# One running sum on GpSimd in place of pairwise sums for the softmax denominators of the first layer

## The chip, the cores and the metric

The kernel runs on one core of a Trainium2 chip. The metric is the device time of one execution in microseconds; of a set of runs the median counts. The engines are TensorE (PE; its weight loads have a row of their own, PEld), VectorE (DVE), ScalarE (ACT) and GpSimd (POOL). SyncE (SP) issues most of the DMAs.

## The reference, cut to what matters

Four layers are added one after the other to `x` (16 batches, 256 channels, 512 positions). Only the first one is touched, an attention with 8 heads of 32 whose keys, queries and values are one projection:

```
xt = transpose(x); qh = heads(xt @ Wq.T)
logits = (scale * qh @ qh.T * cmask + (1 - cmask) * NEG) * rmask
attn = softmax(logits, axis=-1)
x = x + transpose(concat(attn @ qh) @ Wo.T)
```

The other three (a causal convolution, a GRU over time, a second attention) come later in the program and stay as they are. The softmax needs, for every head and query, the sum of the exponentials over 512 keys: the denominator.

## The kernel before, in words

The first layer, `l0_part`, is one software pipeline of all engines. Step `s` does the attention of batch `s`, the row maxima of batch `s+1` and the projections of batches `s+1` and `s+2`. A step has 16 slots. A pair of slots is a segment (`seg = slot // 2`), which is one tile of 128 keys for a group of four heads; segments 0 to 3 are the first group, 4 to 7 the second. The half `hp = slot % 2` is one pair of the four heads. There is no scheduler: every engine runs a list written by hand, and semaphores order the lists against each other.

In a slot PE makes `products`: the mask rows (L660), a maximum tile of batch `s+1` (L668) and the scores (L674). ACT takes the exponential of the scores (L483) into `probs`, DVE reduces the maximum tile (L593). Score and maximum tiles, and the tasks of a slot, take turns in three pairs of PSUM banks (`Ring`), so the maximum tile of a slot goes into the banks that the exponential of the slot before must have read, and without a task between them the scores of a slot go into those that the reduction two slots earlier must have read. In even slots PE adds `weighted_sums` of the segment before (L687, semaphore `o_done`). Tasks have slots of their own (`AT`): projections `q1` in slot 3 and `q0` in slot 11 (L716), transposes `v1`, `v0` in slots 5 and 13 (L723), maxima turned in slots 1 (`mtb`) and 10 (`mta`, L730), the output in slot 15 (L740). The output of a step ends it.

`probs` holds four segments of two tiles. The denominators are made in two stages. POOL adds the tile of each odd segment to that of the even one before (L407, `add_tiles`, eight additions of 128 x 1024 a step). PE multiplies each sum by a matrix of ones (L706, `denominators`) in slots 5, 9, 13 and slot 1 of the next step, two sets to a group of heads. ACT copies the result out (L473, slots 2 and 10). In the last step POOL adds nothing, and PE multiplies every tile with ones (L701).

From there the denominators go through DRAM. SP stores them (L322), reads them back as `den_c` (L352), DVE inverts them (L615, `reciprocal`, slot 5), SP stores the result (L357), and loads it spread over partitions (L328); DVE scales the context with it (L620, `SCALE`, slots 9 and 12). SP's list is in order: behind the first spread load stand the load of the residual (L365), the load of `x` for batch `s+2` (L311), which the projection `q0` of the same step reads, and the mask (L314).

After the last maximum tile of each half, in slots 7 and 15, DVE splits the maxima into three bf16 parts, five small instructions (L539 to L547). `mta` and `mtb` wait for that.

Of the kernel before, what the change touches and what calls it, by code (L numbers as in the profile page):

```python
# [25 lines left out]
ALU = mybir.AluOpType  # L26
# [11 lines left out]
QW = 32  # L38
GH = 4
LAST = B - 1  # L40
# [7 lines left out]
def wait(eng, sem, value):  # L48

    if not (isinstance(value, int) and value <= 0):  # L50
        eng.wait_ge(sem, value)
# [183 lines left out]
def l0_part(nc, g):  # L235
# [1 line left out]
    scale = 1.0 / math.sqrt(D0)  # L237
    SLOTS = 16

    AT = {"mtb": 1, "q1": 3, "v1": 5, "mta": 10, "q0": 11, "v0": 13, "out": 15, "reciprocal": 5, "sums": 10}  # L240
    SCALE = (9, 12)
    SEGS = 8
    NPART = 4
    with ExitStack() as ctx:
# [64 lines left out]
        def _(sp):  # L309
# [73 lines left out]

            pipeline(sp, step, LAST + 1)

        @block.gpsimd
        def _(pool):
            pool.memset(g.x1[:, :, :, 0:PAD], 0.0).then_inc(pad_set, 1)

            def set_masks(half, kind, b):  # L390

                count = b
                if not isinstance(b, int):
                    count = pool.snap(pool.to_reg(b))
                wait(pool, ready[kind], count)
                if not isinstance(b, int):
                    b = pool.snap(pool.to_reg(count + 0))
                pool.tensor_copy(spread[:, half, :, :, 3:4],
                                 g.condT[:, :, bass.ds(b, 1)].rearrange("p k (o u) -> p k o u", u=1).broadcast_to([P, TC, GH, 1]))\
                    .then_inc(masks_set[half], 1)  # L400

            def add_tiles(s, n, hp):

                first, second = 2 * (2 * n % 4) + hp, 2 * ((2 * n + 1) % 4) + hp
                wait(pool, taken["st"], 16 * s + 2 * (2 * n + 1) + hp + 1)
                wait(pool, o_done, SEGS * s + 2 * n + 1)
                pool.tensor_tensor(probs[:, first, :, :], probs[:, first, :, :], probs[:, second, :, :], ALU.add).then_inc(added, 1)  # L407

            def step(s, par):
                if active(s, 1):  # L410
                    set_masks(0, "mta", s + 1)
                    set_masks(1, "mtb", s + 1)
                if active(s, 0) and not (isinstance(s, int) and s == LAST):
                    for n in range(SEGS // 2):
                        for hp in range(2):
                            add_tiles(s, n, hp)

            pool.wait_ge(spread_set, 1)
            pipeline(pool, step, LAST + 1)

        @block.scalar
        def _(act):
# [45 lines left out]

            def evac_den(s, grp):

                wait(act, d_done, SEGS // 2 * s + 2 * (grp + 1))
                wait(act, den_stored, 16 * (2 * s + grp))
                act.activation(den_sb[:, :], d_ps[:, :], ACT.Copy).then_inc(d_taken, 1)  # L473

            def step(s, par):
                for slot in range(SLOTS):
                    seg, hp = slot // 2, slot % 2
                    if active(s, 0):


                        wait(act, d_done, SEGS // 2 * s + seg // 2 - 1)
                        wait(act, ready["st"], 16 * s + slot + 1)
                        act.activation(probs[:, 2 * (seg % 4) + hp, :, :], tasks.bank_of("st", slot)[:, :, :], ACT.Exp, scale=scale)\  # L483
                           .then_inc(taken["st"], 1)
                    if isinstance(s, int) and s in (0, 1):
                        load_gru_weights(SLOTS * s + slot)
                    if isinstance(s, int) and s == LAST and slot in (3, 5, 7, 11):
                        load_gru_biases((3, 5, 7, 11).index(slot))
                    if slot == 1 and active(s, -1):
                        evac_sums(s - 1, 1 - par, 1)  # L490
                    if slot == 2 and active(s, -1) and not (isinstance(s, int) and s > LAST):
                        evac_den(s - 1, 1)
                    if slot == AT["mtb"] and active(s, 0):
                        evac_max(1, "mtb", s)
                    if slot == AT["q1"] and active(s, 1):
                        evac_q(1, "q1", s + 1)
                    if slot == AT["v1"] and active(s, 1):
                        evac_v(1, "v1", s + 1, 1 - par)
                    if slot == AT["mta"] and active(s, 1):
                        evac_max(0, "mta", s + 1)  # L500
                    if slot == AT["sums"] - 1 and active(s, 0):
                        evac_sums(s, par, 0)
                    if slot == AT["sums"] and active(s, 0) and not (isinstance(s, int) and s == LAST):
                        evac_den(s, 0)
                    if slot == AT["q0"] and active(s, 2):
                        evac_q(0, "q0", s + 2)
                    if slot == AT["v0"] and active(s, 2):
                        evac_v(0, "v0", s + 2, par)
                    if slot == AT["out"] and active(s, -1):
                        wait(act, ready["out"], s)  # L510

                        act.activation(g.x1[:, :, bass.ds(s - 1, 1), PAD:],
                                       tasks.bank_of("out")[:, :, :].rearrange("p i (k o c) -> p (i k) o c", k=2, o=1), ACT.Copy)\
                           .then_inc(taken["out"], 1)
# [7 lines left out]
        def _(dve):  # L522
# [49 lines left out]
            def invert_last(grp):  # L572


                dve.wait_ge(d_done, SEGS // 2 * LAST + 2 * (grp + 1))
                dve.wait_ge(den_stored, 16 * 2 * LAST)
                wait(dve, ctx_ready, 2 * LAST + grp if grp else 0)
                dve.reciprocal(den_sb[:, :], d_ps[:, :]).then_inc(d_taken, 1)
# [6 lines left out]
            def step(s, par):  # L585
                for slot in range(SLOTS):
# [18 lines left out]
                               .then_inc(kq_done[idx], 1)  # L605
                    if isinstance(s, int) and (s, slot) in ((LAST, 10), (LAST + 1, 2)):
                        invert_last(s - LAST)
                    if isinstance(s, int) and (s, slot) in ((LAST, 13), (LAST + 1, 2)):
                        scale_last(s - LAST)
                    if isinstance(s, int) and s > LAST:  # L610
                        conv_early(SLOTS * (s - LAST) + slot)
# [19 lines left out]
        def _(pe):  # L631
# [56 lines left out]
                                     probs[:, 2 * (seg % 4) + j // 2, j % 2, :], start=(kt == 0), stop=(kt == TC - 1))  # L688
                last.then_inc(o_done, 1)

            def denominators(s, n):

                grp = n // 2
                if n % 2 == 0:
                    wait(pe, d_taken, 2 * s + grp)
                if isinstance(s, int) and s == LAST:

                    wait(pe, taken["st"], 16 * s + 4 * n + 4)
                    for seg in (2 * n, 2 * n + 1):
                        for j in range(GH):  # L700
                            last = pe.matmul(d_ps[QW * j:QW * j + QW, :], ones[:, :], probs[:, 2 * (seg % 4) + j // 2, j % 2, :],  # L701
                                             start=(seg % 4 == 0), stop=(seg % 4 == 3))
                else:
                    wait(pe, added, SEGS * s + 2 * n + 2)
                    for j in range(GH):
                        last = pe.matmul(d_ps[QW * j:QW * j + QW, :], ones[:, :], probs[:, 2 * (2 * n % 4) + j // 2, j % 2, :],  # L706
                                         start=(n % 2 == 0), stop=(n % 2 == 1))
                last.then_inc(d_done, 1)

            def task(s, par, n, kind):  # L710
# [35 lines left out]
            def step(s, par):  # L746
                for slot in range(SLOTS):

                    products(s, par, slot)
                    if isinstance(s, int) and s == -1:  # L750

                        keep_busy(pe, g, o_ps, 2)
                    if isinstance(s, int) and s > LAST and slot == AT["out"]:
                        pe.wait_ge(o_taken, 2 * B)
                        keep_busy(pe, g, o_ps, 20)
                    for n, (_, kind, idx, off, per) in tasks.at(slot):
                        if kind not in ("st", "max") and active(s, off):
                            tasks.free(pe, s, n)
                            task(s, par, n, kind)
                    seg = slot // 2 - 1  # L760
                    if slot % 2 == 0 and seg >= 0 and active(s, 0):
                        weighted_sums(s, par, seg)
                    if slot % 2 == 0 and seg < 0 and active(s, -1):
                        weighted_sums(s - 1, 1 - par, SEGS - 1)
                    if slot % 4 == 1 and slot > 1 and active(s, 0):
                        denominators(s, (slot - 5) // 4)
                    if slot == 1 and active(s, -1):
                        denominators(s - 1, SEGS // 2 - 1)

            pipeline(pe, step, LAST + 1)  # L770

# [1046 lines left out]
```

## Time and profile before

| | |
|---|---|
| median of 3 runs | 2804.09 us (2798.7 to 2814.0) |
| the profiled execution | 2816.45 us, of which 2814.6 us are the span from first to last instruction |
| busy over the span | PE 2633.3 us (94%), DVE 2097.5 (75%), ACT 1348.0 (48%), POOL 914.2 (32%) |
| first layer | from about 20 to about 775 us; steady steps repeat every 43.7 us |
| denominators in steady steps | 15 x 4 sets of PE multiplications, 120 additions on POOL |

Busy shares are means over stages with different limits, and a busy PE is not PE at its peak. The steady step that is read below begins at 312.23 us (slot 0) and ends at 355.94 us.

### The profile page before, as it was taken

Reading aid. Unit: us, or ns where it says so; the run is one execution under the profiler, and the core shown is the slowest. Engines: PE = TensorE matmul, PEld = TensorE weight load, DVE = VectorE, ACT = ScalarE, POOL = GpSimd, SP = SyncE. Lnnn points to the kernel's source line nnn. Section 1 sums busy time; section 2 is a strip of 40 time slices with the busy share of each in tenths; the row PEclk is TensorE's granted clock in tenths of the full one; section 3 lists DMA queues with packets and bytes.
Section 4 is the critical chain, followed back from the end, with each engine's and each line's share of the span. In section 5 each row is a group of like instructions: output and inputs, shape, how many; then the busy total and the mean of one; then the engine's idle time right before and its main releaser. Section 6 shows DMA issues by size and latency. Waiting matters only on the chain. (4 is left out here: it accounts for less than half of the span.)

```text
span 2814.6 us, 108219 instructions
## 1 busy us (share of the span) xinstructions
PE 2633.3 (94%) x46966; PEld 1503.7 (53%) x46966; DVE 2097.5 (75%) x4263; ACT 1348.0 (48%) x2344; POOL 914.2 (32%) x830
## 2 busy tenths in 40 slices
PE   8999999999989999999999999997999999999986
PEld 4333333333379898989999898983222222222221
DVE  5766666666788887888888887755777777777785
ACT  2555555555322222222322222211888787887876
POOL 1444444444022222222222222111244344344333
PEclk9999999999799999999999999998999999999999
DMA  2310111101100000000000000004344444544532
GB/s 66 94 55 28 54 37 46 55 28 43 27 14 0 0 0 0 0 0 0 0 0 0 0 0 0 0 5 108 74 107 116 107 106 112 114 104 112 115 91 52
DMA packets 120897, 132.05 MB, mean 47 GB/s; under 512 B 31800, under 2 KB 84944, under 8 KB 120674
## 3 DMA queue, kind: packets, MB, share of 16 engines
q1 hardware_dynamic: 114942, 123.12, 17.1%
q10 hardware_dynamic: 5760, 6.56, 0.8%
q8 instruction: 94, 1.54, 0.2%
q14 instruction: 101, 0.83, 0.1%
HBM read 85.29 MB, written 44.30 MB: 46 GB/s over the span
## 5 line engine op out<-in xcount | busy, mean ns | idle before, releaser
L912 PE MATMUL exp_ps<-region,gru_hT 128*16 128x128 f32 x16384 | 498.5, 274 | 39.3 <-DVE gru_hT L1039 7.8
L1582 DVE TENSOR_REDUCE x<-exp_ps 128x2 f32<-128x1024 f32 x352 | 426.0, 1221 | 104.8 <-PE exp_ps L1693 104.3
L912 PEld LDWEIGHTS exp_ps<-region,gru_hT 128*16 128x16 f32 x16384 | 428.3, 103 | 107.8 <-DVE gru_hT L1039 107.8
L845 POOL TENSOR_TENSOR xT<-xT,gru_hT 128x64 f32<-128x64 f32 x256 | 181.0, 707 | 824.6 <-DVE gru_hT L1039 815.6
L1508 ACT ACTIVATE region<-exp_ps,x 128x1024 f32<-128x1024 f32 x336 | 370.2, 1110 | 72.8 <-PE exp_ps L1664 72.8
L407 POOL TENSOR_TENSOR l_probs<-l_probs 128x1024 f32<-128x1024 f32 x120 | 281.1, 2349 | 297.7 <-ACT l_probs L483 220.1
L958 ACT ACTIVATE gru_r<-exp_ps 128x128 f32<-128x128 f32 x256 | 70.9, 277 | 588.1 <-PE exp_ps L912 588.1
L593 DVE TENSOR_REDUCE l_maxes<-exp_ps 128x2 f32<-128x1024 f32 x176 | 214.9, 1221 | 132.8 <-PE exp_ps L668 132.7
L997 DVE SCALAR_TENSOR_TENSOR xT<-x,condT,xT 128x512 f32<-128x512 f32 x420 | 311.0, 781 | 0.0
L897 PE MATMUL exp_ps<-region,gru_x_st 128*32 128x128 f32 x8192 | 272.1, 274 | 11.4 <-POOL gru_x_st L863 11.4
L1677 PE MATMUL bank<-region,x 128*17 128x512 f32 x2048 | 271.5, 602 | 6.7 <-ACT region L1508 3.6
L912 PE MATMUL bank<-region,gru_hT 128*16 128x128 f32 (+1 forms) x8192 | 270.5, 273 | 0.0
L483 ACT ACTIVATE l_probs<-exp_ps 128x1024 f32<-128x1024 f32 x160 | 163.7, 1023 | 194.6 <-PE exp_ps L674 193.7
L897 PEld LDWEIGHTS exp_ps<-region,gru_x_st 128*32 128x32 f32 x8192 | 230.2, 110 | 11.7 <-issue 11.7
L912 PEld LDWEIGHTS bank<-region,gru_hT 128*16 128x16 f32 (+1 forms) x8192 | 227.2, 104 | 0.0
L1508 ACT ACTIVATE region<-bank,x 128x1024 f32<-128x1024 f32 x176 | 195.9, 1113 | 57.8 <-PE bank L1664 57.8
L1582 DVE TENSOR_REDUCE x<-bank 128x2 f32<-128x1024 f32 x160 | 194.5, 1216 | 38.8 <-PE bank L1693 38.0
L668 PE MATMUL exp_ps<-l_kq 32*128 32x512 f32 x704 | 198.4, 639 | 3.2 <-DVE l_maxes L593 1.9
L674 PE MATMUL exp_ps<-l_kq 32*128 32x512 f32 x640 | 178.6, 635 | 0.0
L962 ACT ACTIVATE gru_n<-bank 128x128 f32<-128x128 f32 x256 | 70.9, 277 | 210.7 <-DVE bank L1021 210.7
L1017 DVE TENSOR_TENSOR gru_m<-exp_ps,gru_r 128x128 f32<-128x128 f32 x256 | 74.7, 292 | 121.2 <-PE exp_ps L912 121.2
L1664 PEld LDWEIGHTS exp_ps<-region 55*128 55x128 f16 x672 | 32.2, 93 | 241.0 <-issue 165.2
(182 smaller groups left out, 4240.7 us busy)
## 6 DMA issues: line engine op xcount, KB each, us to landing
region<-key_query_scratch SPq DMA_DIRECT2D x128, 192.0 KB
key_query_scratch<-x SPq DMA_DIRECT2D x48, 256.0 KB, 2.5
key_query_scratch<-region SPq DMA_DIRECT2D x48, 256.0 KB, 2.5
region<-in_x SPq DMA_DIRECT2D x16, 512.0 KB, 4.8
l_xres<-in_x SPq DMA_DIRECT2D x16, 512.0 KB, 4.0
x_scratch<-x SPq DMA_DIRECT2D x16, 512.0 KB, 2.8
l_rden<-rden_scratch SPq DMA_DIRECT2D x120, 64.0 KB, 2.1
l_rden<-rden_scratch SPq DMA_DIRECT2D x240, 32.0 KB, 1.8
```

What stands on the lines that cost most here:

```text
L407: pool.tensor_tensor(probs[:, first, :, :], probs[:, first, :, :], probs[:, second, :, :], ALU.add).then_inc(added, 1)
L483: act.activation(probs[:, 2 * (seg % 4) + hp, :, :], tasks.bank_of("st", slot)[:, :, :], ACT.Exp, scale=scale)\
L593: dve.tensor_reduce(maxes[:, half, qt, 2 * hp:2 * hp + 2], tasks.bank_of("max", slot)[:, :, :], AX_X, ALU.max)\
L668: last = pe.matmul(tasks.bank(at["max"])[:, i, :], kq[rows, 1 - par, half, qt * P:qt * P + P], kq[rows, 1 - par, half, :], start=True, sto ...
L674: last = pe.matmul(tasks.bank(at["st"])[:, i, :], kq[rows, par, grp, kt * P:kt * P + P], kq[rows, par, grp, :], start=False, stop=True)
L845: pool.tensor_tensor(dst, dst, hT[:, q, :, HALF:QW], ALU.add).then_inc(added, 1)
L897: last = pe.matmul(out[QW * j:QW * j + QW, 0:P], x_st[:, par, k, :, :], group_of(wi[:, k, gate, :], j), start=False, stop=True, skip_group ...
L912: last = pe.matmul(out[QW * j:QW * j + rows, cols], hT[:, p, k, state], group_of(wh[:, k, gate, :], j), start=False, stop=True, skip_group ...
L997: dve.scalar_tensor_tensor(out=acc, in0=src, scalar=g.condT[:, tt, tap:tap + 1], in1=acc, op0=ALU.mult, op1=ALU.add).then_inc(conv_done, 1)
L1508: act.activation(probs[:, 2 * (seg % 2) + hp, :, :], pairs[ring.place[2 * slot]][:, :, :], ACT.Exp, scale=factors[:, 2:3])\
L1582: dve.tensor_reduce(maxes[:, half, qt, head % HH:head % HH + 2], pairs[ring.place[2 * slot + 1]][:, :, :], AX_X, ALU.max).then_inc(taken[" ...
L1677: last = pe.matmul(o_ps[QW * j:QW * j + VW, :], v_sb[:, par, kt, GH * grp + j, :], probs[:, 2 * (seg % 2) + j // 2, j % 2, :], start=(kt = ...
```

## The change

POOL keeps a running sum: within a group of four segments it adds the tile of segment 0 to that of segment 1, that to segment 2, that to segment 3. That is three additions for each head pair and group, twelve a step. Each addition waits for the weighted sums of its own segment, since it overwrites that segment's tile. PE multiplies the last tile alone with ones: one set to a group, in slot 11 and in slot 3 of the next step. An exponential now waits for the addition that reads the tile it overwrites, or for the denominators where it is the last tile. The copies out move to slots 12 and 4, the reciprocal to slot 7, the scalings to slots 11 and 13. The last step keeps its way, with its second half of the scaling one slot later.

```diff
-    AT = {"mtb": 1, "q1": 3, "v1": 5, "mta": 10, "q0": 11, "v0": 13, "out": 15, "reciprocal": 5, "sums": 10}
-    SCALE = (9, 12)
+    AT = {"mtb": 1, "q1": 3, "v1": 5, "mta": 10, "q0": 11, "v0": 13, "out": 15, "reciprocal": 7, "sums": 10}
+    SCALE = (11, 13)
...
+        def sums_made(s, seg, hp):
+
+            return 12 * s + 6 * (seg // 4) + 2 * (seg % 4 - 1) + hp + 1
...
-            def add_tiles(s, n, hp):
-
-                first, second = 2 * (2 * n % 4) + hp, 2 * ((2 * n + 1) % 4) + hp
-                wait(pool, taken["st"], 16 * s + 2 * (2 * n + 1) + hp + 1)
-                wait(pool, o_done, SEGS * s + 2 * n + 1)
-                pool.tensor_tensor(probs[:, first, :, :], probs[:, first, :, :], probs[:, second, :, :], ALU.add).then_inc(added, 1)
+            def add_tiles(s, seg, hp):
+
+                own, before = 2 * (seg % 4) + hp, 2 * (seg % 4 - 1) + hp
+                wait(pool, o_done, SEGS * s + seg + 1)
+                if seg % 4 > 1:
+                    wait(pool, added, sums_made(s, seg - 1, hp))
+                pool.tensor_tensor(probs[:, own, :, :], probs[:, own, :, :], probs[:, before, :, :], ALU.add).then_inc(added, 1)
...
-                    for n in range(SEGS // 2):
-                        for hp in range(2):
-                            add_tiles(s, n, hp)
+                    for seg in range(SEGS):
+                        for hp in range(2 if seg % 4 else 0):
+                            add_tiles(s, seg, hp)
...
-                        wait(act, d_done, SEGS // 2 * s + seg // 2 - 1)
+                        if s == LAST and seg >= 4:
+                            wait(act, d_done, 2 * s + seg // 2 - 1)
+                        elif seg % 4 == 3:
+                            wait(act, d_done, 2 * s + seg // 4)
+                        else:
+                            wait(act, added, sums_made(s if seg >= 4 else s - 1, (seg + 4) % 8 + 1, hp))
...
-                    if slot % 4 == 1 and slot > 1 and active(s, 0):
-                        denominators(s, (slot - 5) // 4)
-                    if slot == 1 and active(s, -1):
-                        denominators(s - 1, SEGS // 2 - 1)
+                    if slot == 3 and active(s, -1) and s <= LAST:
+                        denominators(s - 1, 1)
+                    if slot == 11 and active(s, 0) and s != LAST:
+                        denominators(s, 0)
```

PE's list before, from the projection in slot 3 of a steady step to the denominators in slot 5 (L716 `q1`, L687 weighted sums, L723 `v1`, L706 ones):

```order
L716 MATMUL exp_ps<-region,l_wq 128x512 x2
L660 MATMUL exp_ps<-l_max_rows,l_key_rows 128x512 x2
L668 MATMUL bank<-l_kq 128x512 x2
L674 MATMUL exp_ps<-l_kq 128x512 x2
L687 MATMUL bank<-l_probs,l_v 32x512 x4
L660 MATMUL exp_ps<-l_max_rows,l_key_rows 128x512 x2
L668 MATMUL exp_ps<-l_kq 128x512 x2
L674 MATMUL exp_ps<-l_kq 128x512 x2
L723 MATMUL bank<-ident,region 128x128 x4
L706 MATMUL bank<-l_probs,l_ones 32x512 x4
```

The same stretch now (lines moved by about ten: L727 `q1`, L706 ones, L670, L678 and L684 products, L697 weighted sums, L734 `v1`):

```order
L727 MATMUL exp_ps<-region,l_wq 128x512 x2
L706 MATMUL bank<-l_probs,l_ones 32x512 x4
L670 MATMUL exp_ps<-l_max_rows,l_key_rows 128x512 x2
L678 MATMUL bank<-l_kq 128x512 x2
L684 MATMUL exp_ps<-l_kq 128x512 x2
L697 MATMUL bank<-l_probs,l_v 32x512 x4
L670 MATMUL exp_ps<-l_max_rows,l_key_rows 128x512 x2
L678 MATMUL exp_ps<-l_kq 128x512 x2
L684 MATMUL exp_ps<-l_kq 128x512 x2
L734 MATMUL bank<-ident,region 128x128 x4
```

The set of ones that stood behind `v1` is gone, and one stands behind the projection; slot 11 has the same form.

DVE's list before, from slot 5 to slot 8 of a steady step (L593 reductions, L615 the reciprocal, L539 to L547 the split):

```order
L615 RECIPROCAL l_den_c<-l_den_c 128x32
L593 TENSOR_REDUCE l_maxes<-exp_ps 128x2 x2
L539 CAST l_max_spread<-l_maxes 128x16
L541 TENSOR_TENSOR l_max_rest<-l_maxes,l_max_spread 128x16
L543 CAST l_max_spread<-l_max_rest 128x16
L545 TENSOR_TENSOR l_max_rest<-l_max_rest,l_max_spread 128x16
L547 CAST l_max_spread<-l_max_rest 128x16
L593 TENSOR_REDUCE l_maxes<-bank 128x2
```

The same now (L603 reductions, L549 to L557 the split, L625 the reciprocal):

```order
L603 TENSOR_REDUCE l_maxes<-exp_ps 128x2 x3
L549 CAST l_max_spread<-l_maxes 128x16
L551 TENSOR_TENSOR l_max_rest<-l_maxes,l_max_spread 128x16
L553 CAST l_max_spread<-l_max_rest 128x16
L555 TENSOR_TENSOR l_max_rest<-l_max_rest,l_max_spread 128x16
L557 CAST l_max_spread<-l_max_rest 128x16
L625 RECIPROCAL l_den_c<-l_den_c 128x32
L603 TENSOR_REDUCE l_maxes<-bank 128x2
```

The reciprocal has moved from ahead of two reductions and the split to behind them.

## Rows read from the trace of the kernel before

**Rows 1.** Stretches: length, busy us (instructions) of each engine, clock, DMA share, GB/s.

```profile
200.00:400.00 200.00, 194.42 (x1386) 69.17 (x1388) 139.25 (x146) 102.00 (x123) 89.92 (x47) 1.00 0.15 47
```

**Rows 2.** The page's groups: the additions; busy us, mean ns, idle before, releaser.

```profile
L407 POOL TENSOR_TENSOR l_probs<-l_probs 128x1024 f32<-128x1024 f32 x120 | 281.1, 2349 | 297.7 <-ACT l_probs L483 220.1
```

**Rows 3.** Timeline: start us, duration us, engine; ends of slots 1, 5, 9, 13.

```profile
317.06 0.09 PEld L660 LDWEIGHTS bank<-l_max_rows,l_key_rows 4*128 4x128 bf16 x2 [0.84 <-ACT l_probs L483]
...
326.10 1.23 DVE L593 TENSOR_REDUCE l_maxes<-exp_ps 128x2 f32<-128x1024 f32 x1 [0.17 <-PE exp_ps L668]
...
327.58 0.70 PE L668 MATMUL exp_ps<-l_kq 32*128 32x512 f32 x2
...
335.91 1.06 PE L706 MATMUL bank<-l_probs,l_ones 128*32 128x512 f32 x8
...
336.90 0.09 PEld L660 LDWEIGHTS bank<-l_max_rows,l_key_rows 4*128 4x128 bf16 x2 [0.84 <-DVE l_maxes L593]
...
337.20 0.70 PE L668 MATMUL exp_ps<-l_kq 32*128 32x512 f32 x2
...
346.10 0.67 DVE L620 TENSOR_TENSOR l_ctx<-l_ctx,l_rden 128x512 f32<-128x512 f32 x1
...
346.70 1.21 DVE L593 TENSOR_REDUCE l_maxes<-bank 128x2 f32<-128x1024 f32 x1
...
347.97 0.70 PE L668 MATMUL bank<-l_kq 32*128 32x512 f32 x2
```

**Rows 4.** Timeline, PE: the projections in slots 3 and 11, what follows.

```profile
320.57 1.98 PE L716 MATMUL exp_ps<-region,l_wq 128*128 128x512 f32 x4
322.49 0.39 PE L660 MATMUL exp_ps<-l_max_rows,l_key_rows 4*128 4x512 bf16 x2
...
340.82 1.98 PE L716 MATMUL exp_ps<-region,l_wq 128*128 128x512 f32 x4
```

**Rows 5.** The split's first line (ns min/median/max), then the timeline around it.

```profile
L539 DVE CAST l_max_spread<-l_maxes x32: 202/2371/2377, 35.7 to 702.1; 128x16 bf16<-128x16 f32 x32
...
330.04 4.72 POOL L407 TENSOR_TENSOR l_probs<-l_probs 128x1024 f32<-128x1024 f32 x2 [5.79 <-ACT l_probs L483]
...
332.45 2.37 DVE L539 CAST l_max_spread<-l_maxes 128x16 bf16<-128x16 f32 x1
...
333.55 1.06 PE L687 MATMUL bank<-l_probs,l_v 128*32 128x512 f32 x8
...
334.85 0.18 DVE L541 TENSOR_TENSOR l_max_rest<-l_maxes,l_max_spread 128x16 f32<-128x16 f32 x1
...
335.53 0.20 DVE L547 CAST l_max_spread<-l_max_rest 128x16 bf16<-128x16 f32 x1
335.61 1.22 DVE L593 TENSOR_REDUCE l_maxes<-bank 128x2 f32<-128x1024 f32 x1
...
338.61 1.06 PE L687 MATMUL bank<-l_probs,l_v 128*32 128x512 f32 x8
...
339.85 4.65 POOL L407 TENSOR_TENSOR l_probs<-l_probs 128x1024 f32<-128x1024 f32 x2 [5.09 <-PE bank L687]
```

**Rows 6.** Timeline, DVE and SP's queue: reciprocal to the load of `x`; then L311's landing.

```profile
327.24 0.34 DVE L615 RECIPROCAL l_den_c<-l_den_c 128x32 f32<-128x32 f32 x1
327.61 0.34 SPq L357 DMA_DIRECT2D rden_scratch<-l_den_c  x1
329.27 1.71 SPq L328 DMA_DIRECT2D l_rden<-rden_scratch  x4
...
331.55 0.41 SPq L311 DMA_DIRECT2D region<-in_x  x1
...
DMA to landing us min/median/max: 3.5/4.8/6.6
```

**Rows 7.** Stretches in a later layer, as in Rows 1: an idle PE, then work.

```profile
1947.30:1949.80 2.50, 0.01 (x1) 0.04 (x2) 2.50 (x4) 0.00 (x0) 0.00 (x0) 1.00 0.60 209
1949.80:1958.00 8.20, 8.06 (x23) 2.50 (x24) 6.38 (x7) 1.64 (x2) 4.68 (x4) 0.58 0.02 3
```

More of the change, by code:

```diff
@@ L412, in step @@
                     set_masks(1, "mtb", s + 1)
-                if active(s, 0) and not (isinstance(s, int) and s == LAST):
-                    for n in range(SEGS // 2):
-                        for hp in range(2):
-                            add_tiles(s, n, hp)
+                if active(s, 0) and s != LAST:
+                    for seg in range(SEGS):
+                        for hp in range(2 if seg % 4 else 0):
+                            add_tiles(s, seg, hp)
             pool.wait_ge(spread_set, 1)
@@ L469, in evac_den @@
             def evac_den(s, grp):
-                wait(act, d_done, SEGS // 2 * s + 2 * (grp + 1))
+                wait(act, d_done, 2 * s + grp + 1)
                 wait(act, den_stored, 16 * (2 * s + grp))
@@ L490, in step @@
                         evac_sums(s - 1, 1 - par, 1)
-                    if slot == 2 and active(s, -1) and not (isinstance(s, int) and s > LAST):
+                    if slot == 4 and active(s, -1) and s <= LAST:
                         evac_den(s - 1, 1)
@@ L502, in step @@
                         evac_sums(s, par, 0)
-                    if slot == AT["sums"] and active(s, 0) and not (isinstance(s, int) and s == LAST):
+                    if slot == 12 and active(s, 0) and s != LAST:
                         evac_den(s, 0)
@@ L572, in invert_last @@
             def invert_last(grp):
-                dve.wait_ge(d_done, SEGS // 2 * LAST + 2 * (grp + 1))
+                dve.wait_ge(d_done, 2 * LAST + 2 * (grp + 1))
                 dve.wait_ge(den_stored, 16 * 2 * LAST)
@@ L607, in step @@
                         invert_last(s - LAST)
-                    if isinstance(s, int) and (s, slot) in ((LAST, 13), (LAST + 1, 2)):
+                    if isinstance(s, int) and (s, slot) in ((LAST, 14), (LAST + 1, 2)):
                         scale_last(s - LAST)
@@ L689, in weighted_sums, with denominators, denominators_last @@
                 last.then_inc(o_done, 1)
-            def denominators(s, n):
+            def denominators(s, grp):
+                wait(pe, added, sums_made(s, 4 * grp + 3, 1))
+                wait(pe, d_taken, 2 * s + grp)
+                for j in range(GH):
+                    last = pe.matmul(d_ps[QW * j:QW * j + QW, :], ones[:, :], probs[:, 6 + j // 2, j % 2, :], start=True, stop=True)
+                last.then_inc(d_done, 1)
+            def denominators_last(n):
                 grp = n // 2
                 if n % 2 == 0:
[L695 to L704, printed above, removed]
+                    pe.wait_ge(d_taken, 2 * LAST + grp)
+                pe.wait_ge(taken["st"], 16 * LAST + 4 * n + 4)
+                for seg in (2 * n, 2 * n + 1):
                     for j in range(GH):
-                        last = pe.matmul(d_ps[QW * j:QW * j + QW, :], ones[:, :], probs[:, 2 * (2 * n % 4) + j // 2, j % 2, :],
-                                         start=(n % 2 == 0), stop=(n % 2 == 1))
+                        last = pe.matmul(d_ps[QW * j:QW * j + QW, :], ones[:, :], probs[:, 2 * (seg % 4) + j // 2, j % 2, :],
+                                         start=(seg % 4 == 0), stop=(seg % 4 == 3))
                 last.then_inc(d_done, 1)
@@ L764, in step @@
                         weighted_sums(s - 1, 1 - par, SEGS - 1)
-                    if slot % 4 == 1 and slot > 1 and active(s, 0):
-                        denominators(s, (slot - 5) // 4)
-                    if slot == 1 and active(s, -1):
-                        denominators(s - 1, SEGS // 2 - 1)
+                    if slot == 3 and active(s, -1) and s <= LAST:
+                        denominators(s - 1, 1)
+                    if slot == 11 and active(s, 0) and s != LAST:
+                        denominators(s, 0)
+                    if slot % 4 == 1 and slot > 1 and s == LAST:
+                        denominators_last((slot - 5) // 4)
+                    if slot == 1 and s == LAST + 1:
+                        denominators_last(3)
             pipeline(pe, step, LAST + 1)
```

## The prediction, made before the changed kernel ran

> **What bounds the kernel now.** I read the stretches first, since only the first layer changes: in its steady part PE is busy for 194 of 200 us at the full clock of 2.4 GHz, and POOL for 90 [rows 1]. POOL has the room for four more additions a step: each takes 2.35 us [rows 2], twelve are 28.2 us in a step of 43.7. But a busy PE is no proof that a PE instruction taken away is time gained, so I read next, in the timeline of one step, what released PE at the end of each slot that holds a set of ones. A set moves the work behind it by 1.0 us where PE is the limit: L706 starts at 335.91, the next weight load at 336.90 [rows 3]. In slots 1 and 9 that next load was released by others. After slot 1 it starts when ACT has read the scores; after slot 9 when DVE has done a reduction, that of slot 8 [rows 3]. These sets lie in a bubble. The other reading is the order in which DVE, POOL and SP's queue work around slots 7 and 8, where the change is tight.
>
> **Sets that go (slots 1, 5, 9, 13).** Slots 1 and 9 give nothing, for the reason just told. After slot 5 the maximum tile (L668) starts at 327.58; the reduction that frees its banks ends at 326.10 + 1.23 = 327.33, so some 0.2 us are gained. After slot 13 it starts at 347.97, held by a reduction that began at 346.70 behind a scaling (346.10); the scaling moves away, and I give it 0.3 [rows 3]. That is -0.5 us a step, x 15 = **-7.5 us**. The far bound is that all thirty sets saved count in full: -30.
>
> **Sets that stay (slots 3 and 11).** They now stand behind a projection of 1.98 us, where PE is the limit: the next slot's L660 starts at 322.49, just before the projection (320.57 + 1.98) has ended [rows 4], with no gap that could take the set in. Each costs its full 1.0 us. Slot 3 has a projection in 14 of the steps concerned, slot 11 in 14: **+28 us**. The waits for the additions are met: those of segment 7 start after slot 0 and are done 4.7 us later, in slot 2; those of segment 3 end by slot 11. The same holds for the exponentials that wait for additions: each tile's reader has ended at least a slot before.
>
> **POOL against the split.** L539 takes 0.20 us at the shortest and 2.37 in the median [rows 5]: it begins when an addition has just begun and ends 0.06 us after that one's end (330.04 + 4.72 = 334.76; 332.45 + 2.37 = 334.82). So a DVE instruction of this kind stands still while POOL adds. The other four of the split escape this today, since POOL then has nothing until 339.85, and run from 334.85 to 335.73. Now the additions of segment 2 start where that pair starts, and those of segment 3 wait for the weighted sums of slot 8, which end at 333.55 + 1.06 = 334.61. From PE's end to POOL's start takes 0.18 (338.61 + 1.06 = 339.67; 339.85) [rows 5]. So two more additions begin at 334.8, just as L539 ends, and run until 339.5. The remaining four get through one in a gap or not at all, and end near 340.2 in place of 335.73. This is 4.5 us, and DVE's reduction of slot 8 waits behind it; its banks are those that PE waits for ahead of slot 10, where it has no slack today. 15 steps: **+67.5 us**. The bounds are 0 (the chain holds the way once it has it), 2.2 (one addition's length) and 4.7 (two). I take 4.5 since two additions are queued and every step of the chain leaves a gap. The split in slot 15 keeps what it has: segment 7's additions come only after the next slot 0.
>
> **The reciprocal and SP's queue.** The reciprocal (0.34) now stands between the split and that reduction. It takes the cover that L706 had in slot 9, and I give it 0.2 x 14 = **+3**. The larger matter is who waits for it. The load of `x` is issued 4.31 us after the reciprocal starts (327.24 to 331.55), since store and spread load stand ahead in SP's queue, and lands 4.8 later: 336.35. The projection `q0` that reads it starts at 340.82, so there are 4.5 us to spare [rows 4, 6]. Put behind the split, the reciprocal starts at 335.61, 8.4 later, and `x` lands at 344.7, where `q0` would be ready at 341.0: 3.7 us late. What POOL does to the split moves both alike. This is so in the 13 steps that have reciprocal and load: **+48 us**; with the shortest and longest landing, 3.5 and 6.6 [rows 6], 31 to 72.
>
> **The second scaling.** It stands in slot 13 and meets an addition of segment 5 that runs; the reduction of slot 14 is late by that, and the output waits for its banks. I take 0.5 x 14 = **+7**; between 0 and 1.7 (2.35 less 0.67) a step.
>
> **The clock.** PE would now be idle for some 5.4 us ahead of slot 10 and up to 3.7 ahead of `q0`. In a later layer, 2.5 us without PE work were followed by 8.2 us at a mean granted clock of 0.58 [rows 7]: 0.84 of that, 6.9 us, at 1.2 GHz, 3.4 us lost. After the first idle time the slower slots 10 and 11 hide within the 3.7 us for which `q0` waits anyway; what outlasts it counts. Between 0 and 3.4 I take 2.0, x 13 = **+26**.
>
> **The sum.** -7.5 + 28 + 67.5 + 3 + 48 + 7 + 26 = +172 us. Against the profiled execution's 2816.45 that is 2988.5; the median of the runs lies 12.4 us below that execution, so I forecast 2976. ACT's copies in slots 4 and 12, POOL's masks and the last step I cost at nothing: ACT is busy for 102 of 200 us [rows 1], the masks that POOL sets behind the additions are wanted only in slot 10, and the last step has no additions. Were ACT's cover gone, the next exponential would wait for a copy.
>
> **Rivals.**
> 1. POOL does not hold the split: DVE gets through ahead of the third addition. For it speaks that the two starts lie within 0.1 us; against it that five instructions would have to win. Then 2976 - 67.5 = 2909, and 2883 if the clock stays up as well.
> 2. `x` is not late, because it lands in 3.5 us and PE is slower anyway: 2976 - 48 = 2928, and up to 2946 if the clock's fall is then not hidden (1.4 x 13 more).
> 3. Neither: only the sets, the reciprocal and the scaling remain: 2804 - 7.5 + 28 + 3 + 7 = 2835.
> 4. The clock falls in both idle times of every step and both are paid in full: 6.8 in place of 2.0, x 13 = 62 more, 3038. The Trainium skill has this as a rule (TensorE: Matmul & The Clock Gate, HAM oscillation — how this bites in real kernels): a loop in which PE waits once a tile between bursts starts each burst at the lower clock. By that rule every step pays; the rows show falls after single idle times only, so I give it less.
> 5. Faster: PE is the limit throughout, all thirty sets count, and the moved ones cost no more than where they stood: 2804 - 30 = 2774. It decides for this if PE follows at once wherever L706 stood; the releases by ACT and DVE after slots 1 and 9 speak against it, and it needs POOL and the load to cost nothing too.
>
> **How the numbers follow.** The forecast as summed, 2935 to 3015, has 0.58; the first rival 0.14, the second 0.07, the third 0.06, the fourth 0.08, faster 0.05, and 0.02 remain for gains and losses that cancel. The likeliest is 2976. The range leaves out the third, the faster and most of the fourth: 2880 to 3025. A change of 0.5% (14 us) is about what a measurement of this kernel can tell from none. Faster by more 0.05, within it 0.02, slower by more 0.93.
>
> **What would show it.** In the changed profile: steps of 53 to 57 us in place of 43.7; twelve additions a step, those of segments 2 and 3 back to back; one or two instructions of the split behind L549 at 2.3 us; the weight loads of slot 10 released by DVE after some 5 us; `q0` released by the DMA of `x`; the granted clock under 1.00 in the steady part. If the last four instructions of the split stay at 0.2 us, the POOL step is wrong; if `q0` follows slot 11's products at once, the load step is. If steps get shorter than 43.7 us, the reading of the bubbles is.

## The result

The changed kernel takes 2951.61 us in the median of 4 runs (2948.02 to 2958.14), against 2803.8 for the kernel before, measured again beside it: a ratio of 1.0525, interval 1.049 to 1.056. It is 148 us slower. The forecast was 2976, range 2880 to 3025, slower by 172.

The page of after, the changed kernel, busy time over the span of 2946.2 us:

```profile
PE 2634.3 (89%) x46726; PEld 1508.0 (51%) x46726; DVE 2163.5 (73%) x4263; ACT 1348.1 (46%) x2344; POOL 1053.7 (36%) x890
```

PE has 240 records less and is busy no less, and POOL 60 additions more. The stretch that answers to [rows 1]:

```profile
200.00:400.00 200.00, 161.17 (x1070) 57.36 (x1066) 127.93 (x117) 83.87 (x100) 110.86 (x55) 0.92 0.09 29
```

PE is busy for 161 of 200 us in place of 194, at a mean clock of 0.92 in place of 1.00. Where that idle time lies is told by the waits of the layer (who waited for whom: us in total, times, longest us):

```profile
PEld bank L670 <- DVE l_maxes L603: 75.8, 13, 5.9
...
PE exp_ps L727 <- DMA region<-in_x: 21.0, 12, 2.4
```

The first row is PE ahead of slot 10, the second the projection of slot 11. The timeline around slot 8 of one step (start us, us, engine) shows what DVE did before the first:

```profile
444.93 2.18 DVE L549 CAST l_max_spread<-l_maxes 128x16 bf16<-128x16 f32 x1
...
446.03 1.07 PE L697 MATMUL bank<-l_probs,l_v 128*32 128x512 f32 x8
...
447.15 0.19 DVE L551 TENSOR_TENSOR l_max_rest<-l_maxes,l_max_spread 128x16 f32<-128x16 f32 x1
447.21 4.64 POOL L412 TENSOR_TENSOR l_probs<-l_probs 128x1024 f32<-128x1024 f32 x2 [0.15 <-PE bank L697]
...
447.37 2.24 DVE L553 CAST l_max_spread<-l_max_rest 128x16 bf16<-128x16 f32 x1
...
449.64 2.25 DVE L555 TENSOR_TENSOR l_max_rest<-l_max_rest,l_max_spread 128x16 f32<-128x16 f32 x1
451.92 0.20 DVE L557 CAST l_max_spread<-l_max_rest 128x16 bf16<-128x16 f32 x1
452.01 0.34 DVE L625 RECIPROCAL l_den_c<-l_den_c 128x32 f32<-128x32 f32 x1
452.27 1.16 DVE L603 TENSOR_REDUCE l_maxes<-bank 128x2 f32<-128x1024 f32 x1
...
453.48 0.10 PEld L670 LDWEIGHTS bank<-l_max_rows,l_key_rows 4*128 4x128 bf16 x2 [5.85 <-DVE l_maxes L603]
```

The additions of segment 3 start 0.15 us after the weighted sums, and two more instructions of the split now take 2.24 us where [rows 5] have 0.2: one for each addition. L551 slips in ahead. Then come the reciprocal, the reduction, and PE, which has waited for 5.85 us since its last weight load. A little later in the same step stand the load of `x`, the projection that waits for it, and the clock between them (the last two rows are stretches, as in [rows 1]):

```profile
452.38 0.34 SPq L357 DMA_DIRECT2D rden_scratch<-l_den_c  x1
453.82 1.71 SPq L328 DMA_DIRECT2D l_rden<-rden_scratch  x4
...
456.10 0.41 SPq L311 DMA_DIRECT2D region<-in_x  x1
...
461.41 3.27 PE L727 MATMUL exp_ps<-region,l_wq 128*128 128x512 f32 x4 [1.87 <-DMA region<-in_x]
...
448.50:453.50 5.00, 0.01 (x4) 0.02 (x4) 4.93 (x6) 1.51 (x2) 3.35 (x2) 0.82 0.03 7
453.50:458.50 5.00, 5.00 (x26) 1.64 (x30) 2.28 (x2) 1.51 (x2) 0.00 (x0) 0.50 0.56 145
```

The queue is as in [rows 6], but later in the step: from the projection in slot 3 to the reciprocal it was 6.7 us (320.57 to 327.24), and is 19.7 now (432.32 to 452.01). After 5 us without work PE runs slot 10 at 1.2 GHz (granted clock 0.50), and still comes 1.87 us too early for `x`. After that second wait the projection takes 3.27 us in place of 1.98.

The next table has the mean distance from the start of each exponential to that of the next one, over steps 1 to 13 (us). What delays the products of a slot shows in the row of the slot before. Slots that are left out agree within 0.1.

| slot | before | after | difference | what stands there |
|---|---|---|---|---|
| 3 | 3.05 | 4.05 | +1.00 | set of ones behind the projection |
| 5 | 2.72 | 2.45 | -0.27 | set gone |
| 9 | 2.37 | 7.27 | +4.90 | wait for the reduction behind the split, then products at half clock |
| 10 | 2.54 | 3.55 | +1.01 | half clock |
| 11 | 3.06 | 6.68 | +3.62 | set of ones, wait for `x`, half clock |
| 13 | 2.83 | 2.48 | -0.35 | set and scaling gone |
| 15 | 5.67 | 6.08 | +0.41 | output waits for a reduction |
| step | 43.83 | 54.14 | +10.31 | 13 steps: 134 us; steps 0 and 14: +7.7 and +6.7 |

That is 148 us for the steps. The two profiled executions differ by 131.6 only: the layer's last step, which the change hardly touches, took 49.4 us before and 40.2 after, and what follows it took 7.4 us less. The last section comes back to that.

### The profile page after: what moved, and what is told of

Read it like the earlier page. It is cut to its first block and busy times, and to the rows that moved or that the text cites. A ratio compares the mean times of both kernels' runs of the same rounds, so it can differ in the third digit from the quotient of the medians.

```text
span 2946.2 us, 107799 instructions
## 1 busy us (share of the span) xinstructions
PE 2634.3 (89%) x46726; PEld 1508.0 (51%) x46726; DVE 2163.5 (73%) x4263; ACT 1348.1 (46%) x2344; POOL 1053.7 (36%) x890
## 5 line engine op out<-in xcount | busy, mean ns | idle before, releaser
L412 POOL TENSOR_TENSOR l_probs<-l_probs 128x1024 f32<-128x1024 f32 x180 | 423.2, 2372 | 376.6 <-PE bank L697 372.3
L603 DVE TENSOR_REDUCE l_maxes<-exp_ps 128x2 f32<-128x1024 f32 x176 | 215.0, 1221 | 172.8 <-PE exp_ps L678 171.2
L678 PE MATMUL exp_ps<-l_kq 32*128 32x512 f32 x704 | 215.8, 691 | 3.2 <-DVE l_maxes L603 1.9
L493 ACT ACTIVATE l_probs<-bank 128x1024 f32<-128x1024 f32 x96 | 98.2, 1023 | 198.5 <-PE bank L684 197.3
L684 PE MATMUL exp_ps<-l_kq 32*128 32x512 f32 x640 | 174.8, 623 | 0.0
```

Source lines behind the costliest of these rows:

```text
L412: pool.tensor_tensor(probs[:, own, :, :], probs[:, own, :, :], probs[:, before, :, :], ALU.add).then_inc(added, 1)
L603: dve.tensor_reduce(maxes[:, half, qt, 2 * hp:2 * hp + 2], tasks.bank_of("max", slot)[:, :, :], AX_X, ALU.max)\
L678: last = pe.matmul(tasks.bank(at["max"])[:, i, :], kq[rows, 1 - par, half, qt * P:qt * P + P], kq[rows, 1 - par, half, :], start=True, sto ...
L684: last = pe.matmul(tasks.bank(at["st"])[:, i, :], kq[rows, par, grp, kt * P:kt * P + P], kq[rows, par, grp, :], start=False, stop=True)
```

## The experiments

Seven edits take the theory apart: the split stands still behind POOL (A), `x` comes late since SP's queue waits for the reciprocal (B), the clock falls in PE's idle time (C), and the two sets cost what they cost behind a projection (D). An eighth tries to better the kernel before. The table has the mean distances of slots 9, 10 and 11 and of the whole step, as above. The ratios go by runs of the kernel before taken beside each edit (median 2801.1 us for the first four edits, 2803.8 for the others), and are not quotients of the medians.

| kernel | median us | ratio to before (interval) | slot 9 | 10 | 11 | step |
|---|---|---|---|---|---|---|
| before | 2803.8 | | 2.37 | 2.54 | 3.06 | 43.83 |
| after | 2951.6 | 1.0525 (1.049 to 1.056) | 7.27 | 3.55 | 6.68 | 54.14 |
| load first | 2911.6 | 1.0401 (1.037 to 1.0432) | 7.28 | 3.26 | 4.09 | 51.27 |
| sum after split | 2894.7 | 1.0324 (1.0295 to 1.0353) | 2.37 | 2.46 | 9.28 | 51.18 |
| both | 2829.0 | 1.0098 (1.0072 to 1.0124) | 2.37 | 2.46 | 4.09 | 45.99 |
| load first, PE busy | 2890.0 | 1.0318 (1.0298 to 1.0338) | 6.23 | 2.51 | 4.09 | 49.89 |
| PE busy alone | 2971.7 | 1.0573 (1.053 to 1.0615) | 6.23 | 2.51 | 9.41 | 55.2 |
| both, sets in 5 and 13 | 2802.5 | 0.9993 (0.9978 to 1.0009) | 2.37 | 2.46 | 3.09 | 44.3 |
| late load alone | 2891.6 | 1.0308 (1.0272 to 1.0344) | 2.37 | 2.47 | 9.17 | 49.79 |
| before, bubbles | 2800.6 | 0.9986 (0.9971 to 1.0) | 2.37 | 2.55 | 3.06 | 43.49 |

### The load of x first

```diff
                 n = Counts(sp, s, PAIRS)
+                if active(s, 2) and not (isinstance(s, int) and s == -2):
+                    wait(sp, ready["q1"], n(1, 2))
+                    load_x(s + 2)
+                    wait(sp, kq_done[1], n(1, 2))
+                    load_mask(s + 2)
                 if active(s, -1):
                     store_den(1, n(2, 0))
```

The same lines go from their old place behind the spread load.

> The changed kernel, with the load of x (and of the mask) put ahead of the store of the denominators in SP's list, so that it no longer waits for the reciprocal. Theory A (the late load and the fall of the clock lie one over the other): the wait at the projection of slot 11 goes, but slots 10 and 11, which run at half clock after the idle time in slot 9, are no longer hidden; of the 3.6 us that slots 10 and 11 hold above the sets some 2.1 remain, 13 x 1.5 = 20 us off: 2932. Theory B (the late load is a price of its own): 13 x 3.6 = 47 off: 2905.

Measured: 2911.6, 40 us off. That lies nearer the rival, 47, than theory A's 20. The wait for `x` is gone from the list of waits, and slot 11 has fallen to 4.09, its own set over before. So the late load is worth 40 us as the changed kernel stands. My account had put the slow clock into slots 10 and 11 alone; 1.05 us of slot 9 (7.28 against 6.23 with PE kept busy, below) are the clock's too, were there in both kernels, and could not be handed back. Of slots 10 and 11, only 0.72 us (3.26 - 2.54) of slow clock remain, not the 2.1 expected.

### Segment 3's additions behind the split

```diff
                 wait(pool, o_done, SEGS * s + seg + 1)
+                if seg == 3:
+                    wait(pool, split_done, 2 * s + 3)
```

> The changed kernel, with one more wait on POOL: the additions of segment 3 start only when DVE has ended the split of slot 7. Theory A (the split that stands still behind POOL's additions is what PE waits for ahead of slot 10): 4.9 x 15 = 73 us off, 2879; up to 2905 if the idle time at the projection then lets the clock fall and that is no longer hidden. Rival (POOL's four additions more are the price, or the sets in slots 3 and 11): the time stays at 2940 to 2955, or gets longer, since the additions end later.

Measured: 2894.7, 57 us off, inside the range given. POOL does as many additions as in the changed kernel, each later or as late, and slots 9 and 10 are back at 2.37 and 2.46. That settles A and rules out that POOL's load as such is the price. The rest has gone to slot 11: 9.28, with this wait behind it:

```profile
PE exp_ps L729 <- DMA region<-in_x: 43.8, 12, 4.9
```

### Both

> Both edits together. Theory A: what remains are the two sets in slots 3 and 11 (28 us), the reciprocal (3) and the second scaling (6), less 10 for the sets that went: 2804 + 27 = 2831, with steps of 45.5 us and the granted clock at 1.00. Rival (the running sum has a price beyond these two waits): over 2860.

Measured: 2829.0, 2 us from the forecast. A stretch of 200 us, columns as in [rows 1]:

```profile
300.00:500.00 200.00, 179.57 (x1270) 63.02 (x1262) 132.31 (x139) 99.25 (x119) 125.38 (x62) 1.00 0.15 44
```

POOL is busy for 125 of 200 us (90 before, 111 after), and the clock is back. Twelve steps take 45.5 to 45.7 us each, as expected; the first with all parts takes 51.9. Ahead of it the first kind of wait shows once more, at the other split: step 0 has no output at its end, so the additions of segment 7 start while DVE does the split of slot 15.

```profile
96.64 2.37 DVE L555 CAST l_max_spread<-l_max_rest 128x16 bf16<-128x16 f32 x1
...
102.68 0.35 PEld L743 LDWEIGHTS exp_ps<-l_ident,l_max_spread 128*128 128x128 bf16 x4 [5.65 <-DVE l_maxes L605]
```

L555 and L557 are caught (2.37 and 2.25 us), and PE waits for 5.65 us since its last weight load. The 6.4 us (51.9 - 45.5) were in no forecast, so that the time came within 2 us is in part luck; the 45.5 us of a step are not. So the two waits hold 122.6 us of the 148 together, while either edit alone gives 40 or 57: what one wait gives back, the other and the clock take in part.

### PE kept busy in slot 9

```diff
+                    if slot == 9 and active(s, 0) and s != LAST:
+                        wait(pe, d_taken, 2 * s)
+                        keep_busy(pe, g, d_ps, 18)
```

First on top of the load put first:

> The changed kernel with the load first, and 18 multiplications of the identity at the end of slot 9, some 4 us of PE work that nobody reads, inside the 5 us for which PE waits there. Theory A (after the load is moved, the fall of the clock costs some 2 us a step): the granted clock stays at 1.00 and the time is 15 x 2 = 30 us under the kernel with the load first alone, about 2902. Rival (slower slots 10 and 11 are hidden by something else): the same as with the load first alone, within 8 us.

Measured: 2890.0, 21.6 us under the same kernel without the filling. The expectation was 30, so C holds, and by the medians it is smaller; most steps take 49.4 us in place of 51.2, and the first full step 55.8 in place of 52.1, since the split of slot 15 is caught there as in the kernel with both edits. The clock in the same stretch, first without, then with it:

```profile
300.00:500.00 200.00, 165.89 (x1124) 59.15 (x1126) 133.45 (x121) 87.38 (x105) 111.61 (x55) 0.93 0.12 37
```

```profile
300.00:500.00 200.00, 181.99 (x1316) 76.26 (x1318) 137.85 (x129) 91.12 (x110) 114.27 (x56) 1.00 0.13 39
```

With the clock held, this kernel differs from the one with both edits by the split (and the filling that lies inside its wait) alone: 2890.0 - 2829.0 = 61.0 us, 4.07 a step in 15 steps.

Then on the changed kernel as it is:

> The changed kernel with the 18 multiplications of the identity at the end of slot 9 alone, the load left where it is. Theory A (the slow slots 10 and 11 lie inside the time for which the projection waits for x): the clock stays up ahead of the projection, which then waits longer, and the time falls by less than 8 us, to 2944 to 2955. Rival (the fall costs here what it cost with the load first, 21.6 us): 2930.

Measured: 2971.7, 20 us slower than without it. Both expectations missed. The wait for `x` in this kernel:

```profile
PE exp_ps L727 <- DMA region<-in_x: 45.1, 12, 4.8
```

45.1 / 12 = 3.76 us a step in place of 21.0 / 12 = 1.75: the work ahead of the projection got faster by what it then waited longer. That half is as theory A said. What it left out is that a longer second idle time brings the clock down behind it: slot 11 holds 9.41, of which 3.06 are the slot of before, 1.03 the set, 3.76 the wait, and 1.56 remain. In the changed kernel the slow slots had shortened that idle time. This does not explain the whole 20 us. Slots 9 to 11 are 0.65 us a step longer, 8 us in 13 steps. The first full step takes 60.6 us in place of 54.3, as the split of slot 15 is caught there too, and steps 0 and 14 are 1.8 us shorter each. The rest lies outside these steps: the last step took 52.3 us in this profiled execution and 40.2 in that of after, for a cause that was not tested.

### The two sets in slots 5 and 13

On top of both edits (the copies out go to slots 6 and 14, the reciprocal to slot 8; the last step keeps slots 3 and 4):

```diff
-                    if slot == 3 and active(s, -1) and s <= LAST:
+                    if slot == (3 if s == LAST else 5) and active(s, -1) and s <= LAST:
                         denominators(s - 1, 1)
-                    if slot == 11 and active(s, 0) and s != LAST:
+                    if slot == 13 and active(s, 0) and s != LAST:
                         denominators(s, 0)
```

> The kernel with the load first and the additions of segment 3 behind the split, and its two sets of ones moved from slots 3 and 11 to slots 5 and 13 (copies out in slots 6 and 14, reciprocal in slot 8). Theory A (a set costs 1.0 us behind a projection and 0.2 to 0.3 behind a transpose, where PE waits for ACT or DVE anyway): 14 x 2 x 0.75 = 21 us under the kernel with both edits, 2808. Rival (a set costs 1.0 us wherever it stands): 2829.

Measured: 2802.5, 26.6 us off where 21 were expected. D holds: the sets cost 1.0 us each behind a projection (slots 3 and 11 fall from 4.05 and 4.09 to 3.06 and 3.09) and 0.27 and 0.24 behind a transpose (slots 5 and 13 rise from 2.45 and 2.48 to 2.72). Slot 15 is 0.24 shorter besides, which was not expected; the copies out and the reciprocal moved as well. This is also the running sum without the waits that came with it, and it equals the kernel before (0.9978 to 1.0009): thirty sets less on PE, sixty additions more on POOL, no difference.

### The late load alone

The kernel before, with its pairwise sums:

```diff
-"reciprocal": 5
+"reciprocal": 7
...
-    SCALE = (9, 12)
+    SCALE = (11, 13)
```

In the last step the second scaling stands one slot later, as in the changed kernel.

> The kernel before, with its pairwise sums and its sets, and only the reciprocal moved to slot 7 and the scalings to slots 11 and 13. Theory A (the reciprocal behind the split holds SP's queue, and x comes too late whatever POOL does): 13 x 3.7 = 48 us for the wait, up to 13 x 1.7 for the clock after it, 6 for the scaling: 2855 to 2880. Rival (only together with POOL's additions is the load late): within 15 us of before.

Measured: 2891.6, 88 us slower, and 12 above the range. The mechanism needs no running sum:

```profile
PE exp_ps L716 <- DMA region<-in_x: 45.8, 12, 4.9
```

3.8 us a step, as worked out from [rows 6]. Slot 11 holds 9.17 - 3.06 = 6.11 us more, so 2.3 remain for the clock behind that wait, not 1.7. The 6 us for the scaling did not come: slot 15 is at 5.67 as before. In the profiles the steps are 80 us longer together; why the medians differ by 88 is open.

### The kernel before with two sets of work in bubbles

```diff
-    SCALE = (9, 12)
+    SCALE = (9, 13)
...
-                    if slot % 4 == 1 and slot > 1 and active(s, 0):
+                    if slot in ((5, 9, 13) if s == LAST else (7, 9, 13)) and active(s, 0):
                         denominators(s, (slot - 5) // 4)
```

Here too the last step's second scaling stands one slot later.

> The kernel before with the second scaling in slot 13 in place of 12, and the first set of ones in slot 7 in place of 5, where PE waits 1.1 us for ACT. Theory A: 0.2 + 0.3 us a step, 7 us, ratio 0.9975. Rival (these slots are no bound): no difference.

Measured: 0.9986 (0.9971 to 1.0), 12 runs. The steps are 0.34 us shorter in the profile, 5 us in all. Its median is the lowest of all kernels here, but that is no gain that a measurement tells from none.

## Why the prediction was right, point by point

The medians give the terms in a row: both edits against before 2829.0 - 2801.1 = 27.9 (20 to 35 by the interval); the split with the clock held 61.0; the clock 21.6; the late load on top 40.0. Together 150.5. That they close says nothing by itself, since each difference starts where the next one ends; in another order the load and the clock would have other prices, as the second edit with PE kept busy shows.

- **Sets that go.** Forecast -0.5 us a step, measured -0.27 and -0.35 in slots 5 and 13, and next to nothing in slots 1 and 9 (2.53 to 2.45 in after, and 2.37 as before with both edits). The releases in [rows 3] told it rightly.
- **Sets that stay.** Forecast +1.0 each, measured +1.00 in slot 3 and, where nothing else is in slot 11 (both edits), 4.09 - 3.06 = +1.03. With the sets that go, the reciprocal and the scaling these terms were 30.5 us; 27.9 were measured. That is closer than the parts: the 0.2 us for the reciprocal were not paid (slot 9 stands at 2.37 with both edits, as before), and 6.4 us came from the first full step, where the split of slot 15 is caught. The prediction has that split keep what it has; this holds for every step of after, and with both edits for every step but this one.
- **POOL against the split.** Right in place, order and cause: the additions begin as L549 ends, each gap lets one instruction through, PE ahead of slot 10 pays. Forecast 67.5, measured 61.0. The size was read off two additions and a chain behind them; L551 came through before the first, which shortens the chain.
- **The late load.** The 3.7 us a step were forecast from [rows 6]; 3.8 are measured where PE comes at full clock (late load alone; PE busy alone).
- **The second scaling.** In after, L630 takes 2.82 us in slot 13 in most steps, where it meets an addition, and slot 15 is 0.41 longer; forecast 0.5.
- **The clock.** This is the term that was mis-sized. I let the fall outlast the wait for `x` by 2.0 us a step. In after, slots 9 to 11 are 9.53 us longer together; the split makes 3.86 of it (6.23 - 2.37, with PE kept busy), the set 1.03 and the late load 3.76 as at full clock, so 0.88 remain. The fall behind the split hid altogether: it makes slots 9 and 10 longer by 1.05 and 1.01 us, and the wait for `x` is shorter by as much, 1.75 in place of 3.76. What remains fits the half clock behind that second wait, where the projection takes 3.27 us in place of 1.98. Load and clock were 74 us in the sum, and are 40.0 + 21.6 = 61.6.

The rest of the gap to 172 is the split's 6.5 and the sets' 2.6. Of the rivals, the fourth (both idle times paid in full) has its falls, but not its price: the clock is at 0.92 over the steady part, and the falls cost 0.88 us a step where it has 6.8. The Trainium skill (TensorE: Matmul & The Clock Gate, HAM oscillation — how this bites in real kernels) describes a loop in which PE waits once a tile and starts every tile's burst at the lower clock. The trace agrees: the granted clock falls to one half behind the wait ahead of slot 10 in each of the steps 1 to 14. Here the price was hidden by a second wait, and 21.6 us came to light when that was taken away. The first rival failed by the order that [rows 5] show: of five instructions in a chain one got ahead, not all.

## What to carry to other kernels

Work taken from the busiest engine is worth nothing where that engine is released by another; read the releaser at the place itself, and then what the new order puts behind the moved instruction, its queue's later DMAs above all. An addition on GpSimd is not free beside a chain of small VectorE instructions: start it when the chain has ended. Two waits in a row hide each other and each other's fall of the clock, so undo both before judging either.

## What the runs showed of the hardware

With POOL's additions back to back, DVE's waiting instruction goes through in the gap between two of them, each time one: L553 and L555 take 2.24 and 2.25 us, and no instruction of a split takes more than 2.4 in before, after and both edits, never 4.6. Not every DVE instruction is held: with both edits all 256 reductions out of PSUM (L605) take 1.16 to 1.23 us, also the one at 92.94 us, while POOL adds from 91.67 to 96.32.

The clock falls without a long idle time as well. The last step of the layer has no maximum tiles and is all but the same work in all kernels; PE never sits idle for more than 1.2 us in it. From the first to the last exponential of it, before and with both edits:

```profile
706.70:756.10 49.40, 45.66 (x215) 10.69 (x208) 35.35 (x56) 17.32 (x20) 0.00 (x0) 0.69 0.11 28
```

```profile
737.30:772.60 35.30, 31.70 (x215) 8.48 (x208) 35.30 (x49) 17.28 (x19) 5.05 (x2) 1.00 0.15 39
```

The same 215 matmul records take 31.7 us of PE at a granted clock of 1.00 and 45.7 at 0.69, with PE busy for nine tenths either way; with PE busy alone it is 48.9 at 0.64, in a step of 52.3 us. What decides it was not settled. Among these executions it makes 17 us, more than 0.5%, and it may be why the profiled execution of before lay 12 us above its median.
